# Layer-norm statistics of a macaron MoE layer: the bf16 copy moves from ScalarE to GpSimd, the squaring from GpSimd to ScalarE

## The chip, the cores and the metric

The kernel runs on all 8 cores of one Trainium2 chip. Each core works on one of the 8 sequences (2048 tokens of 1024 features) with its own copy of all weights; the cores exchange nothing. The metric is the device time in microseconds of the slowest core. A core has TensorE for matmuls (PE in the profile, PEld for its weight loads), VectorE (DVE), ScalarE (ACT), GpSimd (POOL) and SyncE (SP), each with a queue of its own that runs in order.

## The reference

One layer: a mixture-of-experts FFN, linear attention and the same FFN again, each on a layer norm of the residual stream.

```python
def _layernorm(x, axis=-1, eps=1e-5):
    m = jnp.mean(x, axis=axis, keepdims=True)
    v = jnp.var(x, axis=axis, keepdims=True)
    return (x - m) / jnp.sqrt(v + eps)

x = x + 0.5 * ffn(_layernorm(x))     # 16 experts (hidden 512), top 2, and a shared one (hidden 2048)
x = x + attn(_layernorm(x))          # 16 heads of 64, feature map elu + 1
x = x + 0.5 * ffn(_layernorm(x))
```

## The kernel before

The residual x lies transposed in SBUF for the whole run: `x_sb` is 128 partitions by 8 feature chunks (kc) by 2048 tokens, float32. Tokens are worked on in four tiles of 512 (t = 0 to 3). Three phases follow each other, f1, attn and f2. Each begins with a layer norm and goes on with long runs of matmuls: an FFN computes all 16 experts and the four quarters of the shared one densely for all tokens (lines 558 and 576 gate and up, line 534 down), attn has lines 646 to 824.

The program is written out by hand. `Prog.op` appends an instruction to the queue of the engine named and works out the semaphore waits from the tiles that it reads and writes. Each engine runs its instructions in the order in which they were written down; nothing reorders them.

The layer norm is `plan_ln`. Features lie on partitions, so sums over features are matmuls with a column of ones:

- `stats(t)` runs over kc = 0 to 7. L337: ACT copies x to bf16, into one of the two halves of `t2` (even and odd kc). L340: POOL multiplies that copy with itself into one of the two halves of `t1`. L343: PE adds the column sums of `t2` to PSUM bank t. L348: PE adds those of `t1` to bank 4 + t. So per kc: one ACT, one POOL and two PE instructions, and each buffer comes free when the matmul two chunks back has read it. There are 12 such stages (three phases, four tiles), 96 chunks.
- `rowmath(t)` works on rows of one partition by 512: four DVE operations (L356, L358, L360, L362) make the variance, ACT takes the root (L364), DVE the reciprocal (L366) and a product (L368), and ACT copies both rows to bf16 (L371, L373).
- The order at the end of `plan_ln` is: stats(0), stats(1), rowmath(0), stats(2), rowmath(1), stats(3), rowmath(2), rowmath(3). On ACT, then, the root and the two row copies of rowmath(0) stand between the instructions of stats(1) and those of stats(2), and so on.
- Then, for each t, `bca_mm(t)` spreads the two rows over 128 partitions with matmuls (L379, L382), and `bca_xn(t)` writes the normalized `xn` (L388 on ACT, L393 on DVE, L397 on DVE and POOL in turns), which the matmuls of the phase read.

The weights of an FFN's first two experts are DMAs issued on POOL's queue behind all its instructions of the four stats (L515, L516, L521). In attn one weight slab follows there (L635). Ahead of attn's stats POOL has two DMA issues that wait for the last expert's gate and up matmuls (L625, L629). The stats of attn and f2 are written after all matmuls of the phase before, whose last ones (t = 3) run while ACT and POOL are already free.

Of the kernel before, what the change touches and what calls it, by code (L numbers as in the profile page):

```python
# [10 lines left out]
AF = mybir.ActivationFunctionType  # L11
# [179 lines left out]
def build(n_experts=NE_ALL, do_f1=True, do_attn=True, do_f2=True):  # L191
# [20 lines left out]
    with ExitStack() as ctx:  # L212
        def sb(name, shape, dtype=F32):
            return ctx.enter_context(nc.sbuf_tensor(name, shape, dtype))
# [5 lines left out]
        t1 = sb("t1", [128, 2, TS], BF16)  # L220
        t2 = sb("t2", [128, 2 * TS], BF16)
# [38 lines left out]
        P = Prog()  # L260
        block = ctx.enter_context(nc.Block())

        def R(j):
            return rows[:, j * TS:(j + 1) * TS]
# [7 lines left out]
        def xs(kc, t):  # L272
            return x_sb[:, kc, t * TS:(t + 1) * TS]

        def xns(kc, t):
            return xn[:, kc, t * TS:(t + 1) * TS]
# [9 lines left out]
            reads=[("ident",)], writes=[("ident",)])  # L286
        for par in range(2):
            P.op("pool", lambda e, par=par: e.memset(
                bass.AP(Vsch, par * H * 65 + 64, [[2 * H * 65, 128], [65, H]]), 1.0),
                writes=[("vones",)])  # L290
        P.op("pool", lambda e: e.memset(c_eps[:, :], LN_EPS), writes=[("consts",)])
        P.op("pool", lambda e: e.memset(w_em[:, :], 0.0),
             writes=[("wem", sch) for sch in range(NSCH)])

        for t in range(NT):
# [3 lines left out]
                writes=[("x", fc, t) for fc in range(NC)])  # L299
# [11 lines left out]
             reads=[("bq",)], writes=[("nbq",)])  # L311
# [7 lines left out]
            reads=[("erows",)], writes=[("erows",)])  # L319
# [6 lines left out]
            reads=[("esel",)], writes=[("esel",)])  # L326

        def RB(j):
            return rowsb[:, j * TS:(j + 1) * TS]

        def plan_ln(tag):
            def stats(t):
                for kc in range(NC):
                    par = kc % 2
                    tk = ("t2a",) if par == 0 else ("t2b",)
                    sl = slice(0, TS) if par == 0 else slice(TS, 2 * TS)
                    P.op("act", lambda e, kc=kc, t=t, sl=sl: e.activation(  # L337
                        t2[:, sl], xs(kc, t), AF.Copy),
                        reads=[("x", kc, t)], writes=[tk])
                    P.op("pool", lambda e, kc=kc, sl=sl, par=par: e.tensor_mul(  # L340
                        t1[:, par, :], t2[:, sl], t2[:, sl]),
                        reads=[tk], writes=[("t1", par)])
                    P.op("pe", lambda e, kc=kc, t=t, sl=sl: e.matmul(  # L343
                        pb[t][0:1, :], onec_bf[:, :], t2[:, sl],
                        start=(kc == 0), stop=(kc == NC - 1)),
                        reads=[("ones",), tk], writes=[("pb", t)],
                        inc=True)
                    P.op("pe", lambda e, kc=kc, t=t, par=par: e.matmul(  # L348
                        pb[4 + t][0:1, :], onec_bf[:, :], t1[:, par, :],
                        start=(kc == 0), stop=(kc == NC - 1)),  # L350
                        reads=[("ones",), ("t1", par)], writes=[("pb", 4 + t)],
                        inc=True)

            def rowmath(t):
                pr = t % 4
                P.op("dve", lambda e, t=t: e.tensor_scalar_mul(R(0), pb[t][0:1, :], 1.0 / D),  # L356
                     reads=[("pb", t)], writes=[("rows", 0)])
                P.op("dve", lambda e, t=t: e.tensor_scalar_mul(R(1), pb[4 + t][0:1, :], 1.0 / D),  # L358
                     reads=[("pb", 4 + t)], writes=[("rows", 1)])
                P.op("dve", lambda e: e.tensor_mul(R(2), R(0), R(0)),  # L360
                     reads=[("rows", 0)], writes=[("rows", 2)])
                P.op("dve", lambda e: e.tensor_sub(R(1), R(1), R(2)),  # L362
                     reads=[("rows", 1), ("rows", 2)], writes=[("rows", 1)])
                P.op("act", lambda e: e.activation(R(2), R(1), AF.Sqrt, bias=c_eps[0:1, 0:1]),  # L364
                     reads=[("rows", 1), ("consts",)], writes=[("rows", 2)])
                P.op("dve", lambda e: e.reciprocal(R(1), R(2)),  # L366
                     reads=[("rows", 2)], writes=[("rows", 1)])
                P.op("dve", lambda e: e.scalar_tensor_tensor(  # L368
                    R(2), R(0), -1.0, R(1), op0=ALU.mult, op1=ALU.mult),
                    reads=[("rows", 0), ("rows", 1)], writes=[("rows", 2)])  # L370
                P.op("act", lambda e, pr=pr: e.activation(RB(2 * pr), R(1), AF.Copy),  # L371
                     reads=[("rows", 1)], writes=[("rowsb", 2 * pr)])
                P.op("act", lambda e, pr=pr: e.activation(RB(2 * pr + 1), R(2), AF.Copy),  # L373
                     reads=[("rows", 2)], writes=[("rowsb", 2 * pr + 1)])

            def bca_mm(t):
                pr = t % 4
                ba, bb = t, 4 + t
                P.op("pe", lambda e, pr=pr, ba=ba: e.matmul(  # L379
                    pb[ba][:, :], ones_bf[:, :], RB(2 * pr), start=True, stop=True),  # L380
                    reads=[("ones",), ("rowsb", 2 * pr)], writes=[("pb", ba)])
                P.op("pe", lambda e, pr=pr, bb=bb: e.matmul(  # L382
                    pb[bb][:, :], ones_bf[:, :], RB(2 * pr + 1), start=True, stop=True),
                    reads=[("ones",), ("rowsb", 2 * pr + 1)], writes=[("pb", bb)])

            def bca_xn(t):
                ba, bb = t, 4 + t
                P.op("act", lambda e, bb=bb: e.activation(bsb[:, :], pb[bb][:, :], AF.Copy),  # L388
                     reads=[("pb", bb)], writes=[("bsb",)])
                for kc in range(NC):  # L390
                    tk = ("t2a",) if kc % 2 == 0 else ("t2b",)
                    sl = slice(0, TS) if kc % 2 == 0 else slice(TS, 2 * TS)
                    P.op("dve", lambda e, kc=kc, t=t, ba=ba, sl=sl: e.tensor_mul(  # L393
                        t2[:, sl], xs(kc, t), pb[ba][:, :]),
                        reads=[("x", kc, t), ("pb", ba)], writes=[tk])
                    P.op("dve" if kc % 2 == 0 else "pool",
                         lambda e, kc=kc, t=t, sl=sl: e.tensor_add(  # L397
                             xns(kc, t), t2[:, sl], bsb[:, :]),
                         reads=[tk, ("bsb",)], writes=[("xn", kc, t)])

            stats(0)
            stats(1)
            rowmath(0)
            stats(2)
            rowmath(1)
            stats(3)
            rowmath(2)
            rowmath(3)
            return {"bca_mm": bca_mm, "bca_xn": bca_xn}
# [438 lines left out]
        for t in range(NT):  # L848
# [3 lines left out]
                reads=[("x", fc, t) for fc in range(NC)])  # L852
# [51 lines left out]
```

How the kernel before makes its waits and increments, by code:

```python
                def run(e):  # L178
                    for item in prog:
                        if item[0] == "wait":
                            e.wait_ge(sems[item[1]], item[2])
                        else:
                            inst = item[1](e)
                            for semkey, n in item[2]:
                                inst.then_inc(sems[semkey], n)
```

## Time and profile before

| | us |
|---|---|
| median of 2 runs | 4299.98 (4299.95 to 4300.02) |
| the profiled execution | 4300.24 |
| its span, from first to last instruction of the slowest core (core 6) | 4298.7 |
| spans of the eight cores | 4294.7 to 4298.7 |
| busy: PE / DVE / ACT / POOL | 3940.3 / 2101.8 / 720.8 / 299.2 |
| POOL's squaring, L340 | 105.5 in 96 instructions |
| ACT's bf16 copy, L337 | 59.0 in 96 instructions |

The profile is of one execution. Busy time is the sum of an engine's instructions; what sets the end is read from the chain of work that ended last and from the timeline. A row of the timeline gives start, duration, engine, line, operation, output and input, and how many instructions were merged; in brackets the idle time of the engine before it and who ended it. PEclk is TensorE's granted clock as a share of 2.4 GHz.

### The profile page before, as it was taken

The numbers are of one execution on the slowest core, as the hardware profiler recorded it, in microseconds if no ns is written. First come the engines' busy times: TensorE is split into PE (matmuls) and PEld (weight loads), VectorE is DVE, ScalarE is ACT, GpSimd is POOL, SyncE is SP. The second block draws the span as 40 slices with busy tenths as digits, with TensorE's granted clock in tenths as the row PEclk, the third lists the DMA queues.
The fourth block names the chain that finished last, engine by engine and source line by source line (L and its number), as shares of the span: only waits on it lengthen the run. The fifth ranks groups of instructions, "written<-read, shape, count | busy, mean of one in ns | idle before, by whom it ended". The sixth has DMA issues, their size and how long they took to land.

```text
span 4298.7 us, 50580 instructions; the slowest of 8 cores (4294.7 to 4298.7 us)
## 1 busy us (share of the span) xinstructions
PE 3940.3 (92%) x17496; PEld 1591.4 (37%) x17496; DVE 2101.8 (49%) x3297; ACT 720.8 (17%) x1281; POOL 299.2 (7%) x390
## 2 busy tenths in 40 slices
PE   3689999999999999995887569999999999999999
PEld 0234444444444444431322123444444444444443
DVE  3545454455555555444334454554444555555544
ACT  3111111111111111113233311111111111111111
POOL 5100000000000000013000410000000000000000
PEclk7789999999999999997888679999999999999999
DMA  6012222132213221230020301222123212322112
GB/s 127 1 30 38 42 40 30 30 50 40 30 30 43 36 40 30 33 47 10 1 30 1 50 1 30 40 39 40 30 30 50 40 30 30 46 33 40 30 30 89
DMA packets 122599, 154.28 MB, mean 36 GB/s; under 512 B 3568, under 2 KB 93680, under 8 KB 122352
## 3 DMA queue, kind: packets, MB, share of 16 engines
q0 software_dynamic: 113744, 134.27, 21.0%
q1 hardware_dynamic: 6528, 12.59, 0.9%
q10 hardware_dynamic: 2080, 4.19, 0.3%
q8 instruction: 147, 2.41, 0.2%
q14 instruction: 100, 0.82, 0.1%
HBM read 276.91 MB, written 8.39 MB: 66 GB/s over the span
## 4 chain that ended last, share of the span: by engine, by line
PE 87%; DVE 5%; issue 4%; ACT 2%; POOL 1%; DMA 1%; DVEq 0%; ACTq 0%; POOLq 0%; SPq 0%
PE pb L534 27%; PE pb L576 26%; PE pb L558 26%; PE pb L657 1%; PE pb L824 1%; PE pb L646 1%; PE pb L567 1%; DVE t L393 1%; DVE rows L366 1%; POOL t L340 1%; DMA x_sb<-x_T 1%; DVE xn L397 1%; ACT t L757 0%; ACT t L760 0%; PE pb L813 0%
## 5 line engine op out<-in xcount | busy, mean ns | idle before, releaser
L534 PE MATMUL pb<-h_w,slab 128*128 128x512 bf16 x5120 | 1210.9, 378 | 41.4 <-DVE x_sb L539 4.4
L558 PE MATMUL pb<-xn,slab 128*128 128x512 bf16 x5120 | 1228.8, 383 | 0.0
L576 PE MATMUL pb<-xn,slab 128*128 128x512 bf16 x5120 | 1224.7, 382 | 0.0
L584 DVE TENSOR_TENSOR scr<-sg,w_sb 128x512 f32<-128x512 bf16 x640 | 442.9, 692 | 1281.9 <-ACT sg L581 1281.9
L539 DVE TENSOR_TENSOR x_sb<-x_sb,pb 128x512 f32<-128x512 f32 x1280 | 880.6, 688 | 345.1 <-PE pb L534 343.7
L558 PEld LDWEIGHTS pb<-xn,slab 128*128 128x128 bf16 x5120 | 505.1, 99 | 617.6 <-issue 26.9
L534 PEld LDWEIGHTS pb<-h_w,slab 128*128 128x128 bf16 x5120 | 433.6, 96 | 793.0 <-issue 412.9
L576 PEld LDWEIGHTS pb<-xn,slab 128*128 128x128 bf16 x5120 | 490.4, 98 | 612.1 <-issue 51.3
L581 ACT ACTIVATE sg<-pb 128x512 bf16<-128x512 f32 x640 | 381.3, 596 | 1318.9 <-PE pb L558 1318.8
L587 DVE TENSOR_TENSOR h_w<-scr,pb 128x512 bf16<-128x512 f32 x640 | 440.2, 688 | 162.4 <-PE pb L576 131.5
L572 ACT ACTIVATE w_sb<-pb 128x512 f32<-128x512 f32 x160 | 95.5, 597 | 1653.4 <-PE pb L567 1653.4
L515 POOL DMA_DIRECT2D slab<-WegT x32 | 28.7, 897 | 1479.0 <-PE pb L558 1479.0
L340 POOL TENSOR_TENSOR t<-t 128x512 bf16<-128x512 bf16 x96 | 105.5, 1118 | 272.6 <-ACT t L337 268.9
L646 PE MATMUL pb<-slab,xn 128*128 128x512 bf16 x256 | 68.6, 405 | 39.3 <-DVE t L393 19.6
L427 PE MATMUL pb<-wg_sb,xn 128*128 128x17 bf16 x256 | 16.3, 175 | 92.2 <-POOL xn L397 55.3
L343 PE MATMUL pb<-t,onec_bf 128*1 128x512 bf16 x96 | 50.8, 529 | 52.8 <-ACT t L337 52.8
L521 POOL DMA_DIRECT2D slab<-WedT x32 | 24.2, 755 | 860.0 <-PE pb L534 860.0
L397 POOL TENSOR_TENSOR xn<-t,bsb 128x512 bf16<-128x512 bf16 x48 | 55.2, 1150 | 350.2 <-DVE t L393 350.2
L348 PE MATMUL pb<-t,onec_bf 128*1 128x512 bf16 x96 | 47.4, 494 | 32.1 <-POOL t L340 31.8
L337 ACT ACTIVATE t<-x_sb 128x512 bf16<-128x512 f32 x96 | 59.0, 626 | 78.2 <-PE pb L343 43.5
L366 DVE RECIPROCAL rows<-rows 1x512 f32<-1x512 f32 x12 | 40.1, 3341 | 59.5 <-ACT rows L364 59.5
L567 PE MATMUL pb<-w_em,e_rows 32*128 32x512 bf16 x160 | 63.1, 395 | 4.1 <-ACT w_em L491 4.1
(116 smaller groups left out, 1063.7 us busy)
## 6 DMA issues: line engine op xcount, KB each, us to landing
slab<-WegT POOLq DMA_DIRECT2D x32, 1024.0 KB, 11.6
slab<-WeuT POOLq DMA_DIRECT2D x32, 1024.0 KB, 15.8
slab<-WedT POOLq DMA_DIRECT2D x32, 1024.0 KB, 9.3
slab<-WsgT POOLq DMA_DIRECT2D x8, 1024.0 KB, 11.4
slab<-WsuT POOLq DMA_DIRECT2D x8, 1024.0 KB, 15.5
slab<-WsdT POOLq DMA_DIRECT2D x8, 1024.0 KB, 9.4
out_T<-x_sb SPq DMA_DIRECT2D x4, 2048.0 KB, 7.1
x_sb<-x_T ACTq DMA_DIRECT2D x2, 2048.0 KB, 25.4
```

The lines of the kernel that those rows point to most:

```text
L340: P.op("pool", lambda e, kc=kc, sl=sl, par=par: e.tensor_mul(t1[:, par, :], t2[:, sl], t2[:, sl]), reads=[tk], writes=[("t1", par)])
L397: lambda e, kc=kc, t=t, sl=sl: e.tensor_add(xns(kc, t), t2[:, sl], bsb[:, :]),
L534: P.op("pe", lambda e, kc=kc, oc=oc, bd=bd, par=par: e.matmul(pb[bd][:, :], slab_d(4, kc, oc), h_w[:, par, kc, :], start=(kc == 0), stop=( ...
L539: P.op("dve", lambda e, oc=oc, t=t_d, bd=bd: e.tensor_add(xs(oc, t), xs(oc, t), pb[bd][:, :]), reads=[("pb", bd), ("x", oc, t_d)], writes= ...
L558: P.op("pe", lambda e, sg_i=sg_i, kc=kc, hc=hc, t=t, bg=bg: e.matmul(pb[bg][:, :], slab_g(sg_i, kc, hc), xns(kc, t), start=(kc == 0), stop ...
L567: P.op("pe", lambda e, e_i=e_i, t=t, bw_b=bw_b: e.matmul(pb[bw_b][:, :], e_rows[0:32, e_i * 128:(e_i + 1) * 128], w_em[0:32, t * TS:(t + 1 ...
L572: P.op("act", lambda e, bw_b=bw_b: e.activation(w_sb[:, :], pb[bw_b][:, :], AF.Copy), reads=[("pb", bw_b)], writes=[("wsb",)])
L576: P.op("pe", lambda e, su_i=su_i, kc=kc, hc=hc, t=t, bu=bu: e.matmul(pb[bu][:, :], slab_g(su_i, kc, hc), xns(kc, t), start=(kc == 0), stop ...
L581: P.op("act", lambda e, hc=hc, bg=bg: e.activation(sg[:, hc % 2, :], pb[bg][:, :], AF.Silu), reads=[("pb", bg)], writes=[("sg", hc % 2)])
L584: P.op("dve", lambda e, hc=hc: e.tensor_mul(t2f[:, :], sg[:, hc % 2, :], w_sb[:, :]), reads=[("sg", hc % 2), ("wsb",)], writes=[("scr32",)])
L587: P.op("dve", lambda e, hc=hc, bu=bu, par=par: e.tensor_mul(h_w[:, par, hc, :], t2f[:, :], pb[bu][:, :]), reads=[("scr32",), ("pb", bu)], ...
L646: P.op("pe", lambda e, kc=kc, sch=sch, n=n, bK=bK: e.matmul(pb[bK][:, :], xn[:, kc, sch * 128:(sch + 1) * 128], slab[n][:, kc * 512:(kc + ...
```

## The change

In `stats`, the two elementwise instructions of each chunk trade engines. The bf16 copy of x into `t2` is now a `tensor_copy` on POOL. The square in `t1` is now an ACT activation with the function Square that reads the float32 x itself, not the bf16 copy. With that, `t1` no longer depends on `t2`: both read x. The two matmuls, the buffers, and the order in which everything is written down stay the same.

```diff
-                    P.op("act", lambda e, kc=kc, t=t, sl=sl: e.activation(
-                        t2[:, sl], xs(kc, t), AF.Copy),
+                    P.op("pool", lambda e, kc=kc, t=t, sl=sl: e.tensor_copy(
+                        t2[:, sl], xs(kc, t)),
                         reads=[("x", kc, t)], writes=[tk])
-                    P.op("pool", lambda e, kc=kc, sl=sl, par=par: e.tensor_mul(
-                        t1[:, par, :], t2[:, sl], t2[:, sl]),
-                        reads=[tk], writes=[("t1", par)])
+                    P.op("act", lambda e, kc=kc, t=t, par=par: e.activation(
+                        t1[:, par, :], xs(kc, t), AF.Square),
+                        reads=[("x", kc, t)], writes=[("t1", par)])
```

## Rows read from the trace of the kernel before

**Rows 1.** The chain of work that ended last, shares by line.
```profile
PE pb L534 27%; PE pb L576 26%; PE pb L558 26%; PE pb L657 1%; PE pb L824 1%; PE pb L646 1%; PE pb L567 1%; DVE t L393 1%; DVE rows L366 1%; POOL t L340 1%; DMA x_sb<-x_T 1%; DVE xn L397 1%; ACT t L757 0%; ACT t L760 0%; PE pb L813 0%
```

**Rows 2.** Busy time by stretch: stats of f1, of attn, FFN body; instructions in brackets.
```profile
core 6: us, PE busy (x) PEld busy (x) DVE busy (x) ACT busy (x) POOL busy (x), PEclk, DMA share, GB/s
19.00:82.30 63.30, 30.98 (x66) 5.17 (x66) 29.65 (x25) 26.49 (x44) 39.41 (x37) 0.68 0.34 78
1926.00:1984.40 58.40, 25.89 (x67) 5.11 (x66) 29.60 (x25) 26.63 (x42) 34.00 (x31) 0.68 0.12 19
270.00:1900.00 1630.00, 1611.04 (x7222) 668.61 (x7221) 820.93 (x1193) 213.96 (x372) 46.01 (x55) 1.00 0.24 36
```

**Rows 3.** Timeline of f1's stage t = 2, to the start of t = 3.
```profile
46.10 1.13 ACT L337 ACTIVATE t<-x_sb 128x512 bf16<-128x512 f32 x2
...
46.85 0.59 PE L343 MATMUL pb<-t,onec_bf 128*1 128x512 bf16 x1 [4.33 <-ACT t L337]
46.97 4.92 POOL L340 TENSOR_TENSOR t<-t 128x512 bf16<-128x512 bf16 x4 [5.11 <-ACT t L337]
...
52.06 3.07 POOL L340 TENSOR_TENSOR t<-t 128x512 bf16<-128x512 bf16 x3 [0.17 <-PE pb L343]
...
54.41 0.63 ACT L337 ACTIVATE t<-x_sb 128x512 bf16<-128x512 f32 x1 [0.58 <-PE pb L343]
...
54.95 0.70 ACT L364 ACTIVATE rows<-rows,c_eps 1x512 f32<-1x512 f32 x1
...
55.82 3.34 DVE L366 RECIPROCAL rows<-rows 1x512 f32<-1x512 f32 x1 [6.86 <-ACT rows L364]
...
60.58 1.13 ACT L337 ACTIVATE t<-x_sb 128x512 bf16<-128x512 f32 x2
```

**Rows 4.** Timeline of f1's stage t = 1: its first copy and the root behind it.
```profile
31.77 1.15 ACT L337 ACTIVATE t<-x_sb 128x512 bf16<-128x512 f32 x2 [4.89 <-DMA x_sb<-x_T]
...
40.46 0.70 ACT L364 ACTIVATE rows<-rows,c_eps 1x512 f32<-1x512 f32 x1
```

**Rows 5.** Timeline where the stats of attn and f2 begin, to the first root.
```profile
1910.89 0.87 POOL L629 DMA_DIRECT2D slab<-WvT  x1 [0.84 <-PE pb L576]
...
1926.10 0.38 PE L343 MATMUL pb<-t,onec_bf 128*1 128x512 bf16 x1
...
1941.30 1.28 ACT L364 ACT_TABLE_LOAD   x1
...
1942.59 0.72 ACT L364 ACTIVATE rows<-rows,c_eps 1x512 f32<-1x512 f32 x1
...
2386.21 0.38 PE L343 MATMUL pb<-t,onec_bf 128*1 128x512 bf16 x1
...
2401.62 1.28 ACT L364 ACT_TABLE_LOAD   x1
```

**Rows 6.** POOL's groups by line and shape: busy, mean ns of one.
```profile
L340 POOL TENSOR_TENSOR t<-t 128x512 bf16<-128x512 bf16 x96 | 105.5, 1118 | 272.6 <-ACT t L337 268.9 <-PE pb L343 2.4 <-POOL t L340 1.1
...
L444 POOL TENSOR_SCALAR gsc<-gsc 128x16 f32<-128x16 f32 x32 | 7.0, 246 | 15.0 <-DVE gsc L440 15.0
...
L481 POOL COPY gsc<-gcol 128x4 f32<-128x4 f32 x32 | 4.5, 188 | 11.6 <-DVE gcol L478 11.6
...
L314 POOL TENSOR_SCALAR_AFFINE_SELECT e_rows<-e_rows 32x2560 bf16<-32x2560 bf16 x1 | 2.5, 2460 | 0.2 <-POOL e_rows L313 0.2
```

**Rows 7.** ACT's groups by line: the bf16 copy, and table loads for the root.
```profile
L337 ACT ACTIVATE t<-x_sb 128x512 bf16<-128x512 f32 x96 | 59.0, 626 | 78.2 <-PE pb L343 43.5 <-POOL t L340 29.7 <-DMA x_sb<-x_T 4.9
...
L364 ACT ACT_TABLE_LOAD x2 | 2.6, 1283 | 0.0
```

**Rows 8.** Timeline of f1: first weight DMA issue, and first gate matmuls.
```profile
70.77 0.95 POOL L515 DMA_DIRECT2D slab<-WegT  x1
...
93.39 3.57 PE L558 MATMUL pb<-xn,slab 128*128 128x512 bf16 x8
```

**Rows 9.** Timeline of DVE's variance step: POOL busy beside it, and POOL idle.
```profile
47.62 1.34 DVE L362 TENSOR_TENSOR rows<-rows 1x512 f32<-1x512 f32 x1
...
76.58 0.68 DVE L362 TENSOR_TENSOR rows<-rows 1x512 f32<-1x512 f32 x1
```

## The prediction

> **What bounds the kernel now.** I read the chain of waits first. PE's three FFN lines hold 79% of it, and the change touches none of them [rows 1]. Of the stats it names POOL's squaring, with 1%. So the question is what the 12 stats stages cost outside the matmul bodies. The windows give the ceiling: from the first stats instruction to the end of the rowmath that the phase waits for, f1 spends 63.3 us and attn 58.4 (f2 is like attn), some 180 us or 4.2% of the span, at a clock of 0.68 of 2.4 GHz, while the FFN body runs with PE busy 1611 of 1630 us at 1.00 [rows 2]. All three stretches lie in series with the rest: nothing of the phase can start without xn. What is saved there is saved at the end.
>
> Then the timeline of one stage shows what sets its length. Stage t = 2 of f1 runs from ACT's first copy at 46.10 to the first copy of t = 3 at 60.58, 14.48 us. It has two parts. From 46.10 to 54.95, 8.85 us, ACT must get through eight copies before it comes to the root; from 54.95 to 60.58, 5.63 us, root, reciprocal (3.34) and row copies run one after the other [rows 3]. The first part is POOL's: 3 products take 3.07 us, 1.02 each, four took 4.92, and ACT's copies wait for POOL to give back a half of t2, or for the sum matmul. POOL in turn stands idle for 5.11 us before the stage, since it has nothing to square until ACT, busy with the rows, copies again [rows 3]. The six stages t = 2 and 3 of the three phases look like this one, to 0.05 us. The first root comes after two stages: in f1 it is held by the arrival of x for t = 1 at 31.77 and starts at 40.46, 8.69 us later [rows 4]; in attn and f2 it starts its table load 15.20 and 15.41 us after PE's first sum matmul [rows 5].
>
> **The change part by part.** (1) POOL's product goes, 1.04 to 1.12 us a chunk [rows 3, 6]. (2) ACT's copy goes and a Square of the same shape comes. I take the copy's 0.63 us [rows 7]: same elements, types and engine. (3) POOL gets a float32 to bf16 copy of 128x512, which the trace doesn't have. A line through POOL's own 128x4 copy (188 ns) and the one-input select over 2560 elements (2460 ns) has a slope of 0.89 ns, so 0.64 us at 512 [rows 6]. If POOL is instead paid by bytes, 2048 of float32 are as many as two bf16 inputs, and the copy costs the product's 1.04. The steepest line, from the 128x4 copy to the 128x16 compare (246 ns), has 4.8 ns an element and gives 2.6 us [rows 6]; it compares two operations of which the fixed cost is most, so I take 0.64 and keep 1.04 as the near bound, 2.6 as the far one.
>
> (4) The chain ACT, POOL, PE within a chunk becomes two parallel ones, and POOL no longer waits for ACT: while ACT does the rows, it copies chunks 0 and 1 of the next stage, PE sums chunk 0, and POOL copies chunk 2. In attn and f2 both engines fill two halves under the last down or output matmuls, as ACT and POOL do now: POOL is free of its last waiting DMA issue at 1911.8, 14 us before PE's first sum [rows 5].
>
> A stage of t = 2 or 3, from ACT's first Square at 0. A handover between engines costs 0.12 to 0.17 us [rows 3]; I take 0.15. Square 0 ends at 0.63, its sum matmul runs from 0.78 to 1.37 (0.59 after an idle PE, the 1.2 GHz level). From there PE is the slowest: eight matmuls in 3.57 us, the last one 0.58 long, are 0.43 each at that level [rows 3, 8], 0.85 a chunk, above ACT's 0.63 and POOL's 0.64. The sum of chunk 5 ends at 1.37 + 5 x 0.85 = 5.62, Square 7 starts 0.15 later, the root 0.54 after that (54.41 to 54.95 now), at 6.31. Now it is 8.85, so **2.5 us a stage, 15.2 for six**. DVE's variance is no new gate: it ends at 48.96, 2.9 us into the stage [rows 9].
>
> The first root of f1: copy to 0.64, matmul at 0.79, the squares' at 1.22 to 1.81, Square 7 at 1.81 + 4.25 + 0.15, root at 6.75 in place of 8.69: **1.9**. In attn PE comes warm from the matmuls (0.38 for a sum matmul [rows 5]); then two chunks are one loop of Square 0.63, handover, matmul 0.38, handover, 1.31 us (POOL's copy the same). The third Square starts at 0.22 + 0.38 + 0.15 = 0.75, the fifteenth at 0.75 + 6 x 1.31 = 8.6, the sixteenth at 9.3, the load 0.5 later at 9.8 in place of 15.20: **5.4**, and **5.6** in f2. DVE's four row operations of 0.7 to 1.3 us [rows 9] follow the first stage's sums, which end near 5.2, so they are just in time.
>
> (5) Moved behind the copies, earlier with them, are POOL's weight issues (70.77 in f1 [rows 8]): POOL ends its stats about 9 us earlier, PE needs the weights 7 us earlier, so that cover stays. Nothing else queues on POOL until bca_xn. ACT's queue behind the Squares is rowmath, as now.
>
> Sum: 15.2 + 1.9 + 5.4 + 5.6 = 28.1. The profiled execution took 4300.2 (0.3 above the median of the runs, 1.5 above its span); less 28.1 is **4272**.
>
> Both ends: were PE at 2.4 GHz in all stages, six would reach the root at 5.0 and save 3.8 each, in all 36: 4264. Were it at the lower level in attn's and f2's first stages too, those would save 2.8 and 3.0, in all 23: 4277.
>
> **The rivals.** *POOL's copy costs a product's 1.04.* For it: equal bytes. POOL is then the pace. Copy 3 of a stage can start when matmul 1 has read t2, at 1.98, so the root comes at 3.82 + 3 x 1.04 = 6.94 and a stage saves 1.9; f1's first root 0.6, attn's and f2's 0.8 and 0.9. In all 13.8: 4286. What remains is the head start alone.
>
> *POOL's copy is slow, and the kernel ends later than before.* With P for the copy, the same recurrences give a saving of 6 x (5.03 - 3P) + (6.85 - 6P) + 2 x (13.3 - 12P), about 63.5 - 48P: nothing is left at P = 1.32. At 1.5 it is 4309; beyond about 1.8 eight copies outlast a whole stage and all 96 count, so 2% (86 us) needs some 2.4. Against it: no one-input row of POOL but the short compare is that steep [rows 6]. For it: no row shows POOL converting float32 at this size.
>
> *Square is in no table set with the root.* Now ACT loads a table for the root once in attn and once in f2, 1.28 us, and 1.29 until the root runs [rows 5, 7]; the copy goes with any table. If Square needs a set of its own, ACT switches before each root and each next stage: 5 more loads in f1, 4 on the path in attn and in f2, 13 x 1.29 = 16.8 us of the 28: 4289. Beside it, the Trainium skill (ScalarE: Activation LUTs, "Table sets: the hidden batching unit") says that functions are loaded in sets, and it lists relu, copy, identity and abs, not Square, among those that are in every set; that is the rule that speaks against this edit. The same page ("What ACT_TABLE_LOAD costs") puts a switch at 2.66 us with a drain; by that the 13 switches would be an estimated 35 us and the kernel would end 6 us later than before. Its 1283 ns for the load agree with the row; of the drain no row here tells, since the root runs 1.29 us after the load's start, so it would have to lie ahead of the load.
>
> *POOL's copy and DVE block each other.* DVE's variance takes 1.34 beside a busy POOL, 0.68 beside an idle one [rows 9]: so they do, as now. One copy a stage may lose about as much (0.4 to 0.7); PE's pace of 0.85 against 0.64 takes back 0.2 a chunk. Worth at most 0.3 a stage, it stays inside the first forecast's range.
>
> **How the numbers follow.** The forecast at 4272 (4264 to 4277) has 66%; the copy at 1.04, 4286, 20%; table switches, 4289, 6%; a copy above 1.3, 4300 and more, 6%; anything else 2%. The range reaches from 4263, all warm, to 4291, which takes in the second and third case, and leaves out the slow copy. A measurement here tells about 2% (86 us) from no change. No case but a copy of 2.4 us or an unseen one reaches it: faster 1%, slower 1%, within 2% 98%.
>
> **What would show it.** Right: POOL's L337 group at about 0.64 us, 96 times; ACT's L340 (Square) at 0.63; POOL copying while ACT is on the rows; a distance from first Square to root of 6.3 in the six stages, with Square 7 released by PE's L348 and not by POOL; first roots in attn and f2 at 9.8 after PE's first sum; stats stretches shorter by 7 to 11 us each, and the FFN body as long as now. Wrong: POOL's copy above 1 us, table loads beside Squares, L348 waiting for POOL's line through PE's order, or a body that changes.

## The result, and the profile after

The changed kernel takes 4275.0 us (median; 4274.1 to 4275.5) against 4300.0 (4299.8 to 4300.7). The ratio on record, 0.9933 [0.9919, 0.9947], counts one more execution of the kernel before, at 4317.8, 17 us off the other four; by those four it is 0.9941, so the kernel is 0.6% faster. The forecast was 4272 in a range of 4263 to 4291. The time lies in the range; the text was wrong to call such a difference no change. The profiled execution took 4275.7 against 4300.2, with a span of 4274.2 against 4298.7: 24.5 us less by either. The times given are of executions free of a disturbance that strikes any kernel here; of the experiments below, e9 had one such and so gets no ratio, and e6 had none, so its kernel ran again as e10.

The chain of work that ended last, by line, after the change (compare [rows 1]):

```profile
PE pb L534 27%; PE pb L576 27%; PE pb L558 26%; PE pb L657 1%; PE pb L824 1%; PE pb L646 1%; PE pb L567 1%; DVE t L393 1%; DVE rows L366 1%; DMA x_sb<-x_T 1%; DVE xn L397 1%; ACT t L757 0%; PE pb L343 0%; PE pb L348 0%; ACT t L760 0%
```

POOL's squaring (1%) is gone and no copy of POOL's stands in its place: PE's two sum matmuls, L343 and L348, now have that part of the chain.

Busy time by stretch, after: stats of f1, stats of attn, and the FFN body (compare [rows 2]):

```profile
core 7: us, PE busy (x) PEld busy (x) DVE busy (x) ACT busy (x) POOL busy (x), PEclk, DMA share, GB/s
19.00:75.10 56.10, 25.86 (x66) 5.29 (x65) 26.97 (x26) 26.53 (x44) 23.39 (x36) 0.70 0.43 92
1918.70:1967.06 48.36, 22.60 (x67) 5.20 (x66) 27.28 (x25) 26.25 (x42) 19.75 (x31) 0.72 0.16 22
262.80:1892.80 1630.00, 1611.02 (x7222) 668.96 (x7222) 820.33 (x1193) 213.95 (x372) 45.94 (x55) 1.00 0.25 36
```

f1's stats went from 63.3 to 56.1 us, attn's from 58.4 to 48.4. POOL's busy time there fell from 34.0 to 19.8 us in attn, ACT's did not move (26.6 to 26.3). The FFN body has the same 1611.0 us of PE in 1630.

The groups of POOL and of ACT in `stats`, after (line, engine, operation, shapes, count | busy us, mean ns | idle before, and what ended it; compare [rows 6, 7]):

```profile
L337 POOL CAST t<-x_sb 128x512 bf16<-128x512 f32 x96 | 60.5, 644 | 285.8 <-PE pb L343 220.7 <-DVE x_sb L829 49.3 <-DMA x_sb<-x_T 10.9
...
L340 ACT ACTIVATE t<-x_sb 128x512 bf16<-128x512 f32 x96 | 58.0, 626 | 51.8 <-PE pb L348 44.4 <-DMA x_sb<-x_T 6.5
...
L364 ACT ACT_TABLE_LOAD x2 | 2.6, 1283 | 0.0
```

POOL's copy costs 644 ns on average, ACT's Square 626 to the digit of the copy that it replaced, and ACT still loads a table for the root just twice. Before, ACT's copy waited 29.7 us for POOL; now ACT waits for PE's L348 or for x, and POOL for PE's L343 or for its data. Neither waits for the other.

The timeline of f1's stages t = 1 and 2, after (start, length, engine, line, operation; in brackets the idle time and its releaser; compare [rows 3, 4, 8]):

```profile
32.02 1.15 ACT L340 ACTIVATE t<-x_sb 128x512 bf16<-128x512 f32 x2 [6.48 <-DMA x_sb<-x_T]
35.37 2.35 POOL L337 CAST t<-x_sb 128x512 bf16<-128x512 f32 x3 [0.24 <-PE pb L343]
...
38.94 0.70 ACT L364 ACTIVATE rows<-rows,c_eps 1x512 f32<-1x512 f32 x1
39.82 3.34 DVE L366 RECIPROCAL rows<-rows 1x512 f32<-1x512 f32 x1 [3.14 <-ACT rows L364]
...
44.58 1.13 ACT L340 ACTIVATE t<-x_sb 128x512 bf16<-128x512 f32 x2
45.33 0.58 PE L348 MATMUL pb<-t,onec_bf 128*1 128x512 bf16 x1 [5.42 <-ACT t L340]
...
47.72 0.63 ACT L340 ACTIVATE t<-x_sb 128x512 bf16<-128x512 f32 x1 [0.22 <-PE pb L348]
48.25 4.01 POOL L337 CAST t<-x_sb 128x512 bf16<-128x512 f32 x6 [0.24 <-PE pb L343]
48.57 1.87 ACT L340 ACTIVATE t<-x_sb 128x512 bf16<-128x512 f32 x3 [0.23 <-PE pb L348]
48.62 0.38 PE L348 MATMUL pb<-t,onec_bf 128*1 128x512 bf16 x1
...
50.35 0.70 ACT L364 ACTIVATE rows<-rows,c_eps 1x512 f32<-1x512 f32 x1
51.23 3.34 DVE L366 RECIPROCAL rows<-rows 1x512 f32<-1x512 f32 x1 [4.45 <-ACT rows L364]
...
61.92 0.94 POOL L515 DMA_DIRECT2D slab<-WegT  x1
...
86.19 3.50 PE L558 MATMUL pb<-xn,slab 128*128 128x512 bf16 x8
```

The first root of f1 comes 6.92 us after the first Square (32.02 to 38.94; 8.69 before). Stage t = 2 runs from 44.58 to the root at 50.35, 5.77 us (8.85 before). The cast at 48.25 stands for six: the last of this stage and the first of t = 3, done to 52.26 while ACT is on the root at 50.35; that is the head start. And at 48.6 PE's sum matmul falls from 0.58 and 0.63 to 0.38 us: its clock rises in mid-stage. The six stages t = 2 and 3 take 5.77, 6.25, 6.36, 5.98, 5.79 and 6.24 us, 6.07 on average.

The timeline where the stats of attn and f2 begin, after (compare [rows 5, 9]):

```profile
1918.70 0.38 PE L343 MATMUL pb<-t,onec_bf 128*1 128x512 bf16 x1
...
1923.26 1.17 POOL L337 CAST t<-x_sb 128x512 bf16<-128x512 f32 x2 [0.16 <-POOL t L337]
...
1924.59 3.20 POOL L337 CAST t<-x_sb 128x512 bf16<-128x512 f32 x4 [0.16 <-POOL t L337]
...
1925.85 0.91 DVE L362 TENSOR_TENSOR rows<-rows 1x512 f32<-1x512 f32 x1
...
1929.27 1.28 ACT L364 ACT_TABLE_LOAD   x1
...
1967.06 0.67 DVE L393 TENSOR_TENSOR t<-x_sb,pb 128x512 bf16<-128x512 f32 x1
...
2371.79 0.38 PE L343 MATMUL pb<-t,onec_bf 128*1 128x512 bf16 x1
...
2382.65 1.28 ACT L364 ACT_TABLE_LOAD   x1
```

From PE's first sum to the root's table load it is 10.57 us in attn and 10.86 in f2 (15.20 and 15.41 before). Two casts in a row take 1.17, four beside DVE's row operations 3.20. From 1967.06, where xn begins, to the first sum of f2 at 2371.79 lies attn's matmul stretch: 404.73 us, where the kernel before had 401.77, from the line below, of its own timeline, to f2's first sum at 2386.21 [rows 5]:

```profile
1984.44 0.67 DVE L393 TENSOR_TENSOR t<-x_sb,pb 128x512 bf16<-128x512 f32 x1
```

### The profile page after: what moved, and what is told of

It is laid out like the page before. It is cut to its first block, busy times and chain, and to the rows that moved or that the text cites. A ratio compares the mean times of both kernels' runs of the same rounds, so it can differ in the third digit from the quotient of the medians.

```text
span 4274.2 us, 50465 instructions; the slowest of 8 cores (4269.3 to 4274.2 us)
## 1 busy us (share of the span) xinstructions
PE 3931.1 (92%) x17496; PEld 1593.1 (37%) x17496; DVE 2093.3 (49%) x3297; ACT 719.7 (17%) x1281; POOL 253.8 (6%) x390
## 4 chain that ended last, share of the span: by engine, by line
PE 88%; DVE 5%; issue 3%; ACT 2%; DMA 1%; POOL 1%; DVEq 0%; ACTq 0%; POOLq 0%; SPq 0%
PE pb L534 27%; PE pb L576 27%; PE pb L558 26%; PE pb L657 1%; PE pb L824 1%; PE pb L646 1%; PE pb L567 1%; DVE t L393 1%; DVE rows L366 1%; DMA x_sb<-x_T 1%; DVE xn L397 1%; ACT t L757 0%; PE pb L343 0%; PE pb L348 0%; ACT t L760 0%
## 5 line engine op out<-in xcount | busy, mean ns | idle before, releaser
L534 PE MATMUL pb<-h_w,slab 128*128 128x512 bf16 x5120 | 1210.9, 378 | 41.5 <-DVE x_sb L539 4.4
L539 DVE TENSOR_TENSOR x_sb<-x_sb,pb 128x512 f32<-128x512 f32 x1280 | 880.0, 688 | 345.8 <-PE pb L534 344.4
L534 PEld LDWEIGHTS pb<-h_w,slab 128*128 128x128 bf16 x5120 | 434.2, 96 | 792.4 <-issue 412.6
L576 PEld LDWEIGHTS pb<-xn,slab 128*128 128x128 bf16 x5120 | 490.4, 98 | 612.1 <-issue 51.3
L646 PE MATMUL pb<-slab,xn 128*128 128x512 bf16 x256 | 70.5, 414 | 40.3 <-DVE t L393 20.8
L348 PE MATMUL pb<-t,onec_bf 128*1 128x512 bf16 x96 | 47.4, 494 | 35.1 <-ACT t L340 35.1
L337 POOL CAST t<-x_sb 128x512 bf16<-128x512 f32 x96 | 60.5, 644 | 285.8 <-PE pb L343 220.7
L343 PE MATMUL pb<-t,onec_bf 128*1 128x512 bf16 x96 | 46.9, 488 | 30.9 <-POOL t L337 30.3
L657 PE MATMUL pb<-slab,xn 128*128 128x512 bf16 x256 | 66.0, 404 | 0.0
```

The costliest lines, as they stand in the source:

```text
L534: P.op("pe", lambda e, kc=kc, oc=oc, bd=bd, par=par: e.matmul(pb[bd][:, :], slab_d(4, kc, oc), h_w[:, par, kc, :], start=(kc == 0), stop=( ...
L539: P.op("dve", lambda e, oc=oc, t=t_d, bd=bd: e.tensor_add(xs(oc, t), xs(oc, t), pb[bd][:, :]), reads=[("pb", bd), ("x", oc, t_d)], writes= ...
L576: P.op("pe", lambda e, su_i=su_i, kc=kc, hc=hc, t=t, bu=bu: e.matmul(pb[bu][:, :], slab_g(su_i, kc, hc), xns(kc, t), start=(kc == 0), stop ...
L646: P.op("pe", lambda e, kc=kc, sch=sch, n=n, bK=bK: e.matmul(pb[bK][:, :], xn[:, kc, sch * 128:(sch + 1) * 128], slab[n][:, kc * 512:(kc + ...
L657: P.op("pe", lambda e, kc=kc, sch=sch, n=n, bV=bV: e.matmul(pb[bV][:, :], xn[:, kc, sch * 128:(sch + 1) * 128], slab[2 + n][:, kc * 512:(k ...
```

## The experiments

All were compared with the kernel before in the same session on the same chip (three sessions, in which it took 4300.1 to 4301.2 on average); "stats" is the length of a phase's stats up to its first xn (58.3 us in attn and 58.6 in f2 before; 48.3 and 48.3 after).

**One phase at a time.** e1 has the change in f1 and f2 alone, e2 in attn alone.

```diff
+                    if tag != "attn":      # e2: if tag == "attn":
                         (the change)
+                    else:
                         (the two instructions of the kernel before)
```

> The change in the stats of f1 and f2, attn's stats as before. Theory (each phase's stats save on their own, 7.2 and 10.2 us as the changed kernel's trace has them): 4282.8, with attn's stats at 58.3 us. Attn's matmul stretch behind its stats took 401.8 us in the kernel before and 404.7 on six of eight cores of the changed one. If that excess comes from attn's new stats, the stretch is back at 401.8 here; if it comes from when the stretch starts, it may be 401.8 or 404.7, and the time is up to 3 us more.

> The change in attn's stats alone. Theory: attn's stats 48.3 us in place of 58.3; with attn's matmul stretch at 404.7 the time is 4293, with 401.8 it is 4290. If the three phases did not add up, f1's 7 and f2's 10 us would show up somewhere else than in their own stats stretches.

e1 took 4282.1 to 4284.5, ratio 0.9959 [0.9941, 0.9977]; e2 4292.4 to 4293.2, 0.9982 [0.9968, 0.9995]. The savings, 17.7 and 7.8, add up to the 25 of both, so the phases don't interact, and attn gives less than f2 though its stats shrank as much: in e2 its stats took 47.9 to 48.3 on all cores, and its matmul stretch 404.6 to 404.7 on six of them and 402.1 on cores 1 and 3. In e1, where attn is that of the kernel before, its matmul stretch took 401.5 on seven cores and 404.7 on core 4. So the 3 us don't belong to the new stats; they can come without them.

**What POOL's instruction costs.** e3 keeps the parallel chains but gives POOL an operation of two inputs.

```diff
-                    P.op("pool", lambda e, kc=kc, t=t, sl=sl: e.tensor_copy(
-                        t2[:, sl], xs(kc, t)),
+                    P.op("pool", lambda e, kc=kc, t=t, sl=sl: e.tensor_add(
+                        t2[:, sl], xs(kc, t), xs(kc, t)),
...
-                ... e.tensor_scalar_mul(R(0), pb[t][0:1, :], 1.0 / D),
+                ... e.tensor_scalar_mul(R(0), pb[t][0:1, :], 0.5 / D),
```

> The changed kernel, but POOL's copy is a two-input addition x + x (the mean's factor is halved for it), so POOL's instruction is about as long as the old product while the two chains stay parallel. Theory that the gain is partly POOL's head start and the parallel chains: POOL 1.04 to 1.1 us, 4286 to 4289, some 11 to 14 us faster than before. Rival, that the whole gain is the shorter POOL instruction: 4300.

e5 and e8 go back to the chain of before (ACT copies, POOL reads the copy) and give POOL an instruction of one input there, an added constant in e5, a plain copy in e8, so that `t1` no longer holds the square (e8 adds 1 to its mean in DVE's row operation, so that the root has a positive argument).

```diff
-  ("pool") e.tensor_mul(t1[:, par, :], t2[:, sl], t2[:, sl])       before
+  ("pool") e.tensor_scalar_add(t1[:, par, :], t2[:, sl], 1.0)      e5
+  ("pool") e.tensor_copy(t1[:, par, :], t2[:, sl])                 e8
```

> The kernel before with its old chain (ACT copies, POOL reads that copy, PE sums both), but POOL's product of two inputs is a one-input addition of 1, so t1 holds x + 1 and the variance is not the reference's; the rest of the work is the same. POOL's instruction is then about 0.6 us. Theory that the short POOL instruction gives most of the gain where PE at the lower clock level is the next limit: a stage reaches its root at 6.7 us (8.85 before, 6.3 forecast for the change), first roots of attn and f2 3.7 us sooner, 4278 to 4280. Rival, that the parallel chains and the head start are needed for it: 4290 or more.

> The kernel before with its old chain (ACT copies x, POOL reads that copy, PE sums both), but POOL's product is a plain copy into t1, which took 0.61 us from float32, and 1 is added to its mean in the same row operation: the variance is not the reference's, the rest of the work is the same. (The one-input addition took 1.52 us, so it was no short instruction.) Theory that the short POOL instruction gives most of the gain by itself: a stage reaches its root at 6.7 us (8.85 before, 5.8 to 6.4 with the change), attn's and f2's stats are about 50.4 us (58.3 before, 48.3 with the change), 4276 to 4282. Rival, that the parallel chains and POOL's head start are needed: stats of 54 us or more, 4287 or more.

POOL's group in e3, in e5 and in e8, in this order:

```profile
L337 POOL TENSOR_TENSOR t<-x_sb 128x512 bf16<-128x512 f32 x96 | 99.5, 1068 | 263.1 <-PE pb L343 203.7 <-DVE x_sb L829 49.2 <-DMA x_sb<-x_T 9.7
```

```profile
L340 POOL TENSOR_SCALAR t<-t 128x512 bf16<-128x512 bf16 x96 | 143.5, 1520 | 259.9 <-ACT t L337 259.8
```

```profile
L340 POOL COPY t<-t 128x512 bf16<-128x512 bf16 x96 | 64.4, 682 | 296.6 <-ACT t L337 278.6 <-PE pb L343 13.1 <-POOL t L340 3.4
```

e3 took 4285.1 to 4285.6, 0.9965 [0.9951, 0.9978]: this is the prediction's rival "POOL's copy costs a product's 1.04" made real, at 1.07, and its 4286 was right (its stats saved 12.6 us of the 13.8 forecast). e5 missed its purpose, since the instruction meant to be short took 1520 ns: 4322.3 to 4322.5, 1.0051 [1.0021, 1.008], slower than before. This doesn't test the slow-copy rival: on the old chain anything longer than the product's 1.12 loses, and no run here has a slow instruction on POOL beside parallel chains. e8 took 4285.5 to 4286.7, 0.9967 [0.9954, 0.998], outside both forecasts (4276 to 4282; 4287 or more): its stages took 7.2 to 7.6 us where 6.7 was worked out, and its first roots came after 11.9.

What follows, from the savings in the stats of the three phases (f1, attn, f2; in f1, where x arrives at another moment on each core, the mean over the cores of how much sooner the first xn comes), is a table of two by two:

| saving, us | POOL's instruction 1.07 to 1.12 us on average | 0.64 to 0.68 us |
|---|---|---|
| ACT, POOL, PE in one chain | 0 (before) | 3.9 + 6.5 + 6.3 = 16.7 (e8) |
| two parallel chains | 4.3 + 3.9 + 4.4 = 12.6 (e3) | 7.2 + 10.0 + 10.2 = 27.4 (after) |

16.7 and 12.6 make 29.3: the two halves of the change are of like size and add nearly in full. Neither alone explains the gain. (Their times differ less than their stats do, since e8's attn stretch took 404.3 to 404.7 and e3's 401.8 to 402.5, as below.)

**Is it the missing dependency?** e4 keeps POOL's short copy and lets Square read it.

```diff
-                        t1[:, par, :], xs(kc, t), AF.Square),
-                        reads=[("x", kc, t)], writes=[("t1", par)])
+                        t1[:, par, :], t2[:, sl], AF.Square),
+                        reads=[tk], writes=[("t1", par)])
```

> The changed kernel, but ACT's Square reads POOL's bf16 copy and not x, so the two chains are in series again, POOL first. A two-chunk loop is then Square 0.63, handover, POOL 0.61, handover, about 1.6 us, 0.8 a chunk: hidden under PE's 0.85 at the lower clock level, not at the higher. Theory: at most 0.4 us a stage in the six stages, about 2 us in each first root of attn and f2, 4279 to 4283. Rival, that reading x in parallel is what makes the gain: 4288 or more.

e4 took 4284.7 to 4285.9, 0.9964 [0.995, 0.9977], some 2.5 us beyond the upper forecast. The first roots, at 12.85 and 13.12, came 2.3 later than in the change, as worked out; the stages took 7.05 on average, 1.0 more where at most 0.4 was given. The timeline of a stage in attn of e4 shows what was left out; the line after it is of the change, where POOL goes on in the same stage:

```profile
1941.09 1.14 ACT L340 ACTIVATE t<-t 128x512 bf16<-128x512 bf16 x2
...
1942.02 2.62 POOL L337 CAST t<-x_sb 128x512 bf16<-128x512 f32 x3 [6.96 <-DVE rows L358]
...
1943.08 0.63 ACT L340 ACTIVATE t<-t 128x512 bf16<-128x512 bf16 x1 [0.86 <-POOL t L337]
```

```profile
1938.18 1.47 POOL L337 CAST t<-x_sb 128x512 bf16<-128x512 f32 x2 [6.95 <-PE pb L343]
```

POOL stands idle as long in both. But in the change it has copied three chunks ahead by then and goes on with chunk 3; in e4 it has copied two, and chunk 2 follows only once ACT, back from the rows, has begun the stage's Squares at 1941.09: the half of `t2` is now read by ACT too and is not free before. The third Square then waits 0.86 us for it. (The profile puts POOL's wait down to DVE's L358, which ended 0.1 us before; the code has no such dependency.) So a part of the head start on the next stage comes from the same independence as the shorter loop; which part is worth more, e4 does not tell. In all, its stats save 3.9 + 6.1 + 5.8 = 15.8, near e8's 16.7: what a short POOL instruction gives within one chain, whichever engine goes first.

**Does DVE block POOL's copies?** e9 is the change without DVE's two row operations for the squared mean; the variance lacks that term.

```diff
-                P.op("dve", lambda e: e.tensor_mul(R(2), R(0), R(0)),
-                     reads=[("rows", 0)], writes=[("rows", 2)])
-                P.op("dve", lambda e: e.tensor_sub(R(1), R(1), R(2)),
-                     reads=[("rows", 1), ("rows", 2)], writes=[("rows", 1)])
```

> The changed kernel without DVE's two row operations that square the mean and subtract it, so the variance lacks that term and DVE has no operation of two SBUF inputs beside POOL's copies. In the changed kernel attn's and f2's first root starts its table load 10.6 and 10.9 us after PE's first sum, where 9.8 was forecast. Theory that POOL and DVE blocking each other (POOL's copies up to 0.93 us beside these operations, 0.61 otherwise) is that difference: 9.8 to 10.0 here. Rival, that the handovers in the loop were taken too short: 10.6 stays. The last rowmath of each phase is 1.4 us shorter in either case, so about 4270.

POOL's group in e9:

```profile
L337 POOL CAST t<-x_sb 128x512 bf16<-128x512 f32 x96 | 57.5, 613 | 286.3 <-PE pb L343 220.8 <-DVE x_sb L825 49.7 <-DMA x_sb<-x_T 11.3
```

```profile
1914.35 0.38 PE L343 MATMUL pb<-t,onec_bf 128*1 128x512 bf16 x1
...
1924.23 1.28 ACT L360 ACT_TABLE_LOAD   x1
```

The mean is 613 ns, that of a copy alone, and the longest of the 96 takes 625 (1069 in the change). The first roots came at 9.88 (the lines above, in attn) and 10.18, 0.7 earlier than in the change. So POOL's copies and DVE's two operations with two inputs in SBUF are in each other's way, and of the 0.8 and 1.1 that the first roots missed the forecast by, 0.7 is that. The time, 4260.0 in one execution, fell 10 us below its forecast: the stats gave 1.5 to 2.2 us more a phase, but stretches that the edit does not touch were shorter too (the first FFN by some 3 us, attn's matmuls 402.5, the last FFN 1848.7 to 1849.3 against 1853.7 to 1854.2). Of the last FFN's 5 us, 1.7 come in its first 155 us, in which the granted clock still changes between its two levels, and the rest in ten steps of some 0.35, each at a place where in the change PE waits for DVE's L539 and in e9 it doesn't. The first of these places, on core 7 of the change and of e9 (its L530 is the change's L534):

```profile
2675.02 2.34 PE L534 MATMUL pb<-h_w,slab 128*128 128x512 bf16 x9 [0.19 <-DVE x_sb L539]
```

```profile
2660.63 5.61 PE L530 MATMUL pb<-h_w,slab 128*128 128x512 bf16 x23
```

Why DVE is late at these places in the change, no row shows.

**Where do attn's 3 us come from?** e7 puts four row multiplications on DVE behind the rows of attn, 3 us of delay, so that the matmuls start at another moment.

```diff
+            if tag == "attn":
+                P.op("dve", lambda e: e.tensor_mul(scr32[0:1, :], R(0), R(0)), ...)
+                for _ in range(3):
+                    P.op("dve", lambda e: e.tensor_mul(scr32[0:1, :], scr32[0:1, :], scr32[0:1, :]), ...)
```

> The changed kernel with four row multiplications more on DVE at the end of attn's rowmath, about 3.0 us on the path. Theory, that attn's matmul stretch is 404.7 and not 401.8 because of the moment at which it starts (its clock rises come 13.4 us after the start and then at 64.6, against 13.5 to 13.9 and 61.5): attn's stats are 51.4, the stretch is back at 401.8, and the time stays at 4275, within 1 us. Rival, that the excess has to do with the stats' new instructions: 404.7 stays and the time is 4278 to 4279.

The time came out as forecast, 4275.6 to 4276.3 (0.9941 [0.9922, 0.9961]), with attn's stats at 51.3, 3.0 longer: the delay cost nothing in the end. But it did not go the way that was worked out. The granted clock rose in the first, second and third token tile as early as in the kernel before (13.8, 61.6 and 109.4 us after the first xn). The second of these, from 60 to 64 us after it on e7's core 7:

```profile
core 7: us, PE busy (x) PEld busy (x) DVE busy (x) ACT busy (x) POOL busy (x), PEclk, DMA share, GB/s
2030.22:2034.22 4.00, 4.00 (x15) 1.40 (x13) 0.72 (x2) 0.74 (x2) 0.00 (x0) 0.80 0.00 0
```

But the stretch still took 405, since a later rise, 290 us in, slipped by 3.4. The last FFN took 3.4 us less, in the same ten steps as in e9, and that is what made up for the delay. So half of the theory fell: the clock's rises do shift with the moment of the start, but the forecast time was met by luck, through an FFN that nobody had in view.

**One more wait on the same path.** After the change ACT stands behind the rows of a stage because it also writes their bf16 copies. e6 and e10 (one kernel, run twice) let DVE write them.

```diff
-                P.op("dve", lambda e: e.scalar_tensor_tensor(
-                    R(2), R(0), -1.0, R(1), op0=ALU.mult, op1=ALU.mult),
-                    reads=[("rows", 0), ("rows", 1)], writes=[("rows", 2)])
-                P.op("act", lambda e, pr=pr: e.activation(RB(2 * pr), R(1), AF.Copy), ...)
-                P.op("act", lambda e, pr=pr: e.activation(RB(2 * pr + 1), R(2), AF.Copy), ...)
+                P.op("dve", lambda e, pr=pr: e.tensor_copy(RB(2 * pr), R(1)), ...)
+                P.op("dve", lambda e, pr=pr: e.scalar_tensor_tensor(
+                    RB(2 * pr + 1), R(0), -1.0, R(1), op0=ALU.mult, op1=ALU.mult), ...)
```

> The changed kernel, with the two row copies taken off ACT: DVE writes both bf16 rows itself, so ACT no longer stands still from the root to the end of the reciprocal. Theory, that what remains of a stage is ACT's 5.6 us of rows in series with its Squares: stats go on at once behind the root, rowmath follows rowmath at about 8.2 us on DVE, stats of attn and f2 take about 40.5 us in place of 48.3, f1 8 less, 4252. Rival, that DVE's chain of rows was the limit already: 4273 to 4276. Attn's matmul stretch may be 401.8 or 404.7.

> The changed kernel with the row copies moved from ACT to DVE, once more, for its time: the first look showed stats of 43.2 to 43.5 us in attn and f2 (48.3 with the change, 40.5 forecast) on the die that ran undisturbed, with spans of 4252 to 4255 there. Theory: 4256, faster than the changed kernel by some 19 us. Rival, that other cores or the matmul stretches give that back: 4262 or more.

The timeline of f1's stage t = 2 in e10:

```profile
39.50 4.96 ACT L340 ACTIVATE t<-x_sb 128x512 bf16<-128x512 f32 x8
39.77 3.34 DVE L366 RECIPROCAL rows<-rows 1x512 f32<-1x512 f32 x1 [3.14 <-ACT rows L364]
...
43.21 0.62 DVE L368 CAST rowsb<-rows 1x512 bf16<-1x512 f32 x1
43.75 1.11 DVE L370 SCALAR_TENSOR_TENSOR rowsb<-rows 1x512 bf16<-1x512 f32 x1
...
48.08 0.72 ACT L364 ACTIVATE rows<-rows,c_eps 1x512 f32<-1x512 f32 x1 [3.62 <-DVE rows L362]
...
48.97 3.34 DVE L366 RECIPROCAL rows<-rows 1x512 f32<-1x512 f32 x1 [0.98 <-ACT rows L364]
```

ACT runs all eight Squares of the stage while DVE is on the reciprocal and the copies of the stage before; the reciprocals stand 9.20 us apart (39.77 to 48.97; 8.2 was forecast), in the change 11.41 (39.82 to 51.23). The root at 48.08 waits for DVE's L362: the pace is now DVE's row operations. The stats take 43.3 to 43.5 in attn and 43.2 in f2 (40.5 was forecast), and the kernel 4255.2 to 4255.5: 0.9896 [0.9878, 0.9914] against before, 20 us less than the change. It beats both kernels.

## Why the prediction was right or wrong, point by point

**Where it was wrong: what can be told apart.** The step that failed is the sentence "A measurement here tells about 2% (86 us) from no change", and with it the 98% put on no change. No run gives that 2%. The two runs of before lay 0.07 us apart (4299.95 and 4300.02), and the executions of one kernel here spread by 0.3 to 2.4 us, but for the one at 4317.8; a difference of 25 us is ten times the widest. The working itself gave 92 in 100 to cases that end below 4300 by 11 us or more (66, 20 and 6). Read against the spread of the runs, that was a forecast of faster by 0.3 to 0.8%, and faster by 0.6% is what came.

**The sum.** Forecast 28.1, measured 24.5. Term by term:

| term | forecast | measured |
|---|---|---|
| six stages t = 2 and 3 | 15.2 | 6 x (8.85 - 6.07) = 16.7 |
| first root of f1 | 1.9 | 8.69 - 6.92 = 1.8 |
| first root of attn | 5.4 | 15.20 - 10.57 = 4.6 |
| first root of f2 | 5.6 | 15.41 - 10.86 = 4.6 |
| attn's matmul stretch | 0 | 401.77 - 404.73 = -3.0 |

The first four make 27.7, and the lengths of the stats, from core 6 before to core 7 after, say the same: 7.2 + 10.0 + 10.2 = 27.4, of the forecast's 28.1. So the sum for the stats was right to 3%, in part by luck: the six stages gave 1.5 more than forecast and the first roots 1.9 less. What was lost, 3 us, was lost outside of them, in a term that the forecast put at nothing.

**What bounds.** That the stats lie in series with the rest, so that what is saved there is saved at the end, held but for those 3 us. The forecast named a body that changes as a thing that would prove it wrong, and looked for it in the FFN; the FFN body stayed (1611.0 of 1630). It changed in attn's matmuls. The windows show how, on core 7 (first xn at 1967.06) and on core 3 (first xn at 1966.40), each the same stretch of its second and third token tile:

```profile
core 7: us, PE busy (x) PEld busy (x) DVE busy (x) ACT busy (x) POOL busy (x), PEclk, DMA share, GB/s
2014.00:2018.00 4.00, 0.84 (x3) 0.19 (x2) 3.06 (x7) 0.69 (x2) 0.79 (x1) 1.00 0.00 0
2018.00:2021.00 3.00, 1.33 (x3) 0.38 (x4) 2.90 (x5) 0.00 (x0) 1.51 (x2) 0.50 0.00 0
...
2027.00:2031.00 4.00, 4.00 (x11) 1.07 (x10) 0.72 (x2) 0.93 (x2) 0.00 (x0) 0.50 0.00 0
...
2075.00:2079.00 4.00, 4.00 (x11) 1.07 (x9) 0.72 (x2) 0.96 (x2) 0.00 (x0) 0.50 0.00 0
```

```profile
core 3: us, PE busy (x) PEld busy (x) DVE busy (x) ACT busy (x) POOL busy (x), PEclk, DMA share, GB/s
2026.40:2030.40 4.00, 4.00 (x15) 1.50 (x14) 0.72 (x2) 1.09 (x3) 0.00 (x0) 0.79 0.00 0
2074.40:2078.40 4.00, 4.00 (x15) 1.20 (x14) 0.00 (x0) 0.61 (x2) 0.00 (x0) 0.82 0.00 0
```

Between two token tiles PE waits for xn (busy 0.84 of 4 us at 2014), and the granted clock falls to 1.2 GHz, half speed. With PE busy all of the 4 us again, core 7 still stands at 0.50 and gets through 11 matmuls, while on core 3, at the same distance from its start, the clock rises within the window (0.79 on average) and 15 get through; its stretch took 401.86 (to 2368.26). The rise of the second tile comes 64.5 to 64.6 us after the first xn on the six cores with the long stretch, 61.6 to 61.7 on cores 3 and 5, and 61.3 to 61.6 on the cores of before; that of the third is 3 us late too. Three us at half speed lose 1.5, so two such delays are an estimated 3.0, the whole of the term. The Trainium skill (TensorE: Matmul & The Clock Gate, "What's actually happening") says that the chip's watch on PE's activity runs freely and does not start anew with the kernel, so that the moment of a rise varies. The two cores agree with that: the same work in the same run is granted its clock 3 us apart, counted from its start. e1's core 4 shows it without the new stats, and e7 that it doesn't end there. So the term has a cause that lies in the clock. The trace of before gave no hint of it: its eight cores took 401.6 to 401.9.

**The stages.** Forecast 6.31 at the lower clock, with PE as the pace. They took 5.77 to 6.36. The slow ones are the forecast; the fast ones are those in which the clock rises in mid-stage, as at 48.6 in f1's t = 2. The upper bound of the saving, 5.0 with PE at full clock, was reached by none. Square 7 follows PE's L348 (0.23 before the last three at 48.57), POOL releases nothing: as forecast. (The handover from PE to ACT took 0.22 to 0.23, where 0.15 was taken.)

**The first roots of attn and f2.** Forecast 9.8, measured 10.57 and 10.86. The loop of 1.31 a pair of chunks is right: casts that start at 1923.26 and 1924.59 are 1.33 apart. What failed is the step "worth at most 0.3 a stage" on DVE and POOL. In the six stages, where PE at the lower clock is the pace, it held: they take 6.04 on average in e9 and 6.07 in the change. Here PE is at full clock, POOL and ACT are the pace, and nothing hides it: the four casts at 1924.59, beside DVE's rows, took 3.20 where two take 1.17. e9 gives it a size, 0.7 each.

**POOL's copy.** The estimate of 0.64 was right: 0.61 alone, 0.64 on average, 1.07 at the longest (the 0.93 in e9's expectation was too little). The line through two far rows did well here. That was luck in part, for e5's one-input instruction of the same size cost 1.52; the rule that one input is cheap would have missed by a factor of 2.5. The Trainium skill (GPSIMD Engine Reference, "4.1 Engine selection") puts two-input elementwise work on GpSimd at about twice VectorE's time and says that "1-input is roughly line-rate"; the cast fits, at 0.61 where POOL's product took 1.04, and e5's instruction, at 1.52, does not.

**The other rivals.** The product's price gives 4285.5 (e3; 4286 forecast). Table switches did not come: there are 28 table loads in the whole kernel, as before, and two of them for the root. In f1 the load at 17.93, ahead of the first Square, serves Squares and roots; in attn and f2 the first 16 Squares run ahead of the root's load, under the table that the phase before had left, and the other 16 behind it. The Trainium skill (ScalarE: Activation LUTs, "Table sets: the hidden batching unit") doesn't list Square among the functions of every set; these loads show no set of its own for it. The slow copy needs an instruction of 1.3 us or more, and the copy takes half of that; what 1.5 us would cost on the new chain (4309 was forecast) no run shows.

**The cover of the weights.** POOL's first weight issue moved from 70.77 to 61.92, 8.9 us earlier, the first gate matmuls from 93.39 to 86.19, 7.2: forecast 9 and 7. Neither profile has a wait of PE for a weight DMA, so PE does not wait longer for weights than it did.

## What to carry to other kernels

Where engines hand each chunk on in a chain with two buffers, two things are to be had, and they add: a shorter instruction at the pace-setting engine, and a second reader of the source in place of a reader of the copy, which lets one engine run ahead while the other is held up elsewhere. Look next at what holds the other one up: here the row copies on ACT were worth 20 us more. And judge a forecast by the spread of the runs, not by a round percentage; two runs 0.07 us apart tell that 86 us is far too wide, though later ones spread by up to 2.4.

## What the runs showed of the hardware that was not expected

- Matmul stretches that no edit touches differ between runs and cores by 3 to 6 us: attn's 401.3 to 405.1, the last FFN 1848.7 to 1854.4 (1850.4 to 1850.8 in e7). In attn it is the moment at which the granted clock rises in a token tile. In the last FFN it is the clock in the first 155 us (1.7 us in e9), and behind it, at 1.00, ten places where DVE frees PE's bank 0.2 us late in the change and not in e7 and e9 (3.4 to 3.6 us in all); why it is late there stays open. In a change of 25 us this is a tenth of the effect or more, and a forecast should allow for it.
- POOL's price goes by the operation, not by the number of inputs or bytes. At 128x512 and with no DVE operation in its way, the cast from float32 takes 0.61 us, the bf16 copy (e8) 0.61, the product of two bf16 1.04, the sum of two float32 (e3) 1.03 and adding a constant to bf16 (e5) 1.48; the averages are 0.64, 0.68, 1.12, 1.07 and 1.52.
- DVE's two operations on rows of one partition that read two inputs in SBUF (L360, L362) lengthen a POOL copy of 128 partitions, from 0.61 to 1.07 at the most, and are lengthened by it (L362 from 0.68 to 0.91, L360 from 0.67 to 1.09). L356 and L358, which read PSUM, don't: with these two alone left, in e9, no copy takes more than 0.63.
